# A two-layer tower kernel: FFN sizes, the joined stretch and its semaphores in another order

## The chip, the cores and the metric

The kernel runs on one core of a Trainium2 chip. The metric is the device time of one execution in microseconds (us), median of several runs. The engines are TensorE (PE in the rows; PEld is its weight load), VectorE (DVE), ScalarE (ACT), Pool (POOL) and SyncE (SP), whose queue issues nearly all DMAs. Each engine runs its own instructions in order and waits for others by semaphores.

## The reference, cut to what matters

```python
h = tok(log_dt, Lambda, x, 1024)                    # 32 batches x 128 rows x 1024
h = concatenate([broadcast(cls_tok), h], axis=1)    # 129 rows
h = h + attn(layernorm(h), Wqk, Wqk_b, Wv, Wv_b, Wo, Wo_b)     # 8 heads of 16
h = h + ffn(layernorm(h), W_org, lora_down, lora_up, lora_keys, Wq)
h = h + attn1(layernorm(h), eta)
h = h + ffn1(layernorm(h), gamma, beta, w1, b1, w3, b3)        # int8-like fake quantisation
# ffn: base = x @ W_org.T; q = mean(x, rows) @ Wq.T
#      coeffs = softmax(q @ keys.T / sqrt(128)); x -> down (8 experts of rank 64) -> coeffs -> up
```

## The kernel before

Three phases follow each other: `token_phase` (the first 225 us), `attend_phase` (225 to 673.7 us) and `last_phase` (the rest). At a phase's end all engines meet, Pool clears the phase's semaphores and all meet again: that is `Sems.clear`, whose two lines are 66 (`clear_and_free_semaphores`) and 67 (`all_engine_barrier`). `attend_phase` has two `Sems` objects, `s` and `cl`, which take semaphores as their names first occur.

`attend_phase` has a loop of steps, written out by `unrolled` for every engine: in step i each stage with offset o works on batch i + o. So in step i TensorE projects batch i (`project_q`, `project_k`, `project_v`), scores it, and finishes the output of batch i - 2; ScalarE copies queries and keys (`keys`, line 1136, the "query copy"), exponentiates the scores of batch i - 1 (`exps`, lines 1144 and 1146), takes the high half of batch i - 4 (`high_1`, line 1127); VectorE takes the low half of it (`low_1`, line 1408). ScalarE also rounds quantised weights in odd steps (`integers`, line 1152). Every large operand is split in a high and a low float16 half.

Beside the loop the FFN weights come in, 16 slots of 128 x 1024: `ffn_in` issues the load of slot t in step 2t on SyncE. ScalarE takes each slot's size (`size`, line 1156: the sum of absolute values per row, 1.04 us, and a read of the accumulator); `sizes` has slot t in step t + 18, and slots 14 and 15 follow behind the loop. From the sizes a scale is made for the FFN weights (`class_scale`, `scale`).

The joined stretch stands behind the loop, written by hand for every engine: the last batches' remaining stages (`at(stage, b)`), the class row's attention (`class_values`, line 1004, two instructions a batch; then `aop`, `yc`), the turning of the original weight in eight blocks (`org(kt)`: TensorE turns, ScalarE takes the high half, VectorE the low half, line 1461), the other eight weight tiles (`rest(t)`, line 1467), the router (`qr`, `sr`, `er`, `ct`, `coeft`, lines 1078 to 1097) and the class row's base product (`base(kt)`, lines 1016 to 1018). It ends with a transposing DMA (line 848), for which SyncE waits (line 847) for the seventh `rest`.

## Time and profile before

| what | us |
|---|---|
| median of 3 runs | 1787.42 |
| the runs | 1785.70, 1787.79, 1787.42 |
| profiled execution | 1784.11 |
| its span, first to last instruction | 1782.4 |
| loop, 264.5 to 514 (steps 2 to 24): mean granted clock | 1.00 |
| loop, 514 to 600: mean granted clock | 0.96 |
| joined stretch, 600 to 673.7: mean granted clock | 0.68 |
| last phase, 677.5 to 1780.7: TensorE busy | 1080.7 |

The span is the program from the first to the last instruction of the profiled execution; 1.7 us lie around it. A granted clock of 1.00 is 2.4 GHz, 0.50 is 1.2 GHz. Idle time of an engine costs nothing unless another one waits for it.

### The profile page before, as it was taken

Reading aid. Unit: us, or ns where it says so; the run is one execution under the profiler, and the core shown is the slowest. Engines: PE = TensorE matmul, PEld = TensorE weight load, DVE = VectorE, ACT = ScalarE, POOL = GpSimd, SP = SyncE. Lnnn points to the kernel's source line nnn. Section 1 sums busy time; section 2 is a strip of 40 time slices with the busy share of each in tenths; the row PEclk is TensorE's granted clock in tenths of the full one; section 3 lists DMA queues with packets and bytes.
Section 4 is the critical chain, followed back from the end, with each engine's and each line's share of the span. In section 5 each row is a group of like instructions: output and inputs, shape, how many; then the busy total and the mean of one; then the engine's idle time right before and its main releaser. Section 6 shows DMA issues by size and latency. Waiting matters only on the chain.

```text
span 1782.4 us, 35761 instructions
## 1 busy us (share of the span) xinstructions
PE 1651.1 (93%) x13931; PEld 1084.2 (61%) x13931; DVE 1435.5 (81%) x3037; ACT 815.0 (46%) x1338; POOL 171.7 (10%) x416
## 2 busy tenths in 40 slices
PE   2488889999999998999999999999999999999986
PEld 1377778888887765555565565555655655556532
DVE  7999779999999773778788787887887878878776
ACT  5699658888988540223323233232232332323321
POOL 1000022222222100000000000000000000000000
PEclk7689979999999769999999999999999999999989
DMA  1163658999988464324324234243242342423311
GB/s 50 36 179 95 140 151 231 246 244 243 256 239 216 143 154 110 74 60 88 92 66 106 65 73 103 59 94 82 65 107 64 79 98 62 109 66 67 89 36 39
DMA packets 349052, 203.83 MB, mean 114 GB/s; under 512 B 299360, under 2 KB 321136, under 8 KB 348944
## 3 DMA queue, kind: packets, MB, share of 16 engines
q1 hardware_dynamic: 348640, 202.25, 46.7%
q8 instruction: 69, 1.13, 0.3%
q10 hardware_dynamic: 304, 0.13, 0.1%
q14 instruction: 39, 0.32, 0.1%
HBM read 59.39 MB, written 71.64 MB: 74 GB/s over the span
## 4 chain that ended last, share of the span: by engine, by line
PE 57%; DVE 3%; issue 0%; DMA 0%; ACT 0%; POOL 0%; DVEq 0%; SPq 0%
PE tw_y L1762 6%; PE tw_y L1761 6%; PE tw_y L1760 6%; PE tw_h L1771 6%; PE tw_h L1839 6%; PE tw_ubank L1748 3%; PE tw_ubank L1750 3%; PE tw_ubank L1749 3%; PE tw_y L1827 3%; PE tw_y L1829 3%; PE tw_y L1828 3%; PE tw_r L1807 1%; PE tw_r L1803 1%; PE tw_r L1805 1%; PE tw_gram L1780 1%; PE tw_r L1804 1%
## 5 line engine op out<-in xcount | busy, mean ns | idle before, releaser
L1963 ACT ACTIVATE tw_q<-tw_yb 128x1024 bf16<-128x1024 f32 x32 | 33.8, 1058 | 430.5 <-DVE tw_yb L1658 430.5
L1990 POOL TENSOR_TENSOR tw_s<-tw_v,tw_mhalf 128x1 f32<-128x1 f32 x32 | 48.6, 1519 | 753.5 <-DVE tw_v L1669 753.5
L1839 PE MATMUL tw_h<-w_quant,tw_q2T 128*128 128x512 bf16 x512 | 118.5, 385 | 0.4 <-DMA tw_q2T<-tw_q 0.4
L1771 PE MATMUL tw_h<-w_quant,tw_qT 128*128 128x512 bf16 x512 | 115.7, 379 | 1.5 <-DVE tw_ob L2048 0.9
L1935 ACT ACTIVATE tw_hb<-tw_hb 128x1024 f32<-128x1024 f32 x32 | 33.8, 1057 | 156.8 <-DVE tw_hb L2082 156.8
L270 PE MATMUL tok_out<-w_ffn,tok_g 128*128 128x256 f32 x192 | 66.5, 432 | 37.4 <-DVE w_ffn L418 20.8
L2126 DVE TENSOR_SCALAR tw_sums<-tw_rrs 1x1 f32 (+1 forms) x32 | 4.5, 142 | 117.9 <-PE tw_ubank L1809 117.9
L1827 PE MATMUL tw_y<-w_ffn,tw_uTh 128*128 128x512 f16 x256 | 97.3, 380 | 0.0
L1760 PE MATMUL tw_y<-w_ffn 128*128 128x512 f16 x256 | 97.0, 379 | 0.0
L1761 PE MATMUL tw_y<-w_ffn 128*128 128x512 f16 x256 | 97.0, 379 | 0.0
L1762 PE MATMUL tw_y<-w_ffn 128*128 128x512 f16 x256 | 97.0, 379 | 0.0
L1760 PE MATMUL tw_y<-w_ffn,tw_xT 128*128 128x512 f16 x256 | 97.0, 379 | 0.0
L1761 PE MATMUL tw_y<-w_ffn,tw_xT 128*128 128x512 f16 x256 | 97.0, 379 | 0.0
L1762 PE MATMUL tw_y<-w_ffn,tw_xT 128*128 128x512 f16 x256 | 97.0, 379 | 0.0
L1829 PE MATMUL tw_y<-w_ffn,tw_uTl 128*128 128x512 f16 x256 | 97.0, 379 | 0.0
L1828 PE MATMUL tw_y<-w_ffn,tw_uTh 128*128 128x512 f16 x256 | 97.0, 379 | 0.0
L1748 PE MATMUL tw_ubank<-w_ffn 128*128 128x128 f16 x512 | 87.5, 220 | 2.0 <-DVE tw_read L2181 2.0
L1839 PEld LDWEIGHTS tw_h<-w_quant,tw_q2T 128*128 128x128 bf16 x512 | 50.6, 99 | 62.9 <-issue 3.6
L1771 PEld LDWEIGHTS tw_h<-w_quant,tw_qT 128*128 128x128 bf16 x512 | 49.9, 98 | 62.2 <-DMA tw_qT<-tw_q 2.7
L1749 PE MATMUL tw_ubank<-w_ffn 128*128 128x128 f16 x512 | 87.5, 220 | 0.0
L1750 PE MATMUL tw_ubank<-w_ffn 128*128 128x128 f16 x512 | 87.4, 220 | 0.0
L1748 PE MATMUL tw_ubank<-tw_xT,w_ffn 128*128 128x128 f16 x512 | 86.6, 219 | 0.0
(588 smaller groups left out, 4920.3 us busy)
## 6 DMA issues: line engine op xcount, KB each, us to landing
x_scratch<-tok_st SPq DMA_DIRECT2D x64, 256.0 KB, 4.3
x_scratch<-w_quant SPq DMA_DIRECT2D x32, 512.0 KB, 3.4
xp_scratch<-w_quant SPq DMA_DIRECT2D x32, 512.0 KB, 5.3
tw_x<-x_scratch SPq DMA_DIRECT2D x32, 512.0 KB, 4.6
out<-tw_ob SPq DMA_DIRECT2D x32, 512.0 KB, 5.1
w_quant<-x_scratch SPq DMA_DIRECT2D x19, 512.0 KB, 4.6
w_ffn<-in_L_ffn_w SPq DMA_DIRECT2D x32, 256.0 KB, 4.0
w_ffn<-x_scratch SPq DMA_DIRECT2D x8, 512.0 KB, 4.5
```

The costliest lines, as they stand in the source:

```text
L270: pe.matmul(out[i % 2][:, j, :], g1[i % 4][:, j].rearrange("p a b -> p (a b)"), ee[i % 4][:, j, :], start=True, stop=False)
L1748: pe.matmul(ubank[:, j, :], hi, xT[odd][:, kt, :], start=(kt == 0), stop=False)
L1749: pe.matmul(ubank[:, j, :], hi, xT[odd][:, KT + kt, :], start=False, stop=False)
L1750: last = pe.matmul(ubank[:, j, :], lo, xT[odd][:, kt, :], start=False, stop=(kt == KT - 1))
L1760: pe.matmul(y[:, cols], xT[odd][:, kt, :], hi, start=(kt == 0), stop=False)
L1761: pe.matmul(y[:, cols], xT[odd][:, kt, :], lo, start=False, stop=False)
L1762: pe.matmul(y[:, cols], xT[odd][:, KT + kt, :], hi, start=False, stop=False)
L1771: last = pe.matmul(h[:, cols], qT[:, kt, :], w["w1"][:, kt, cols], start=(kt == 0), stop=(kt == KT - 1))
L1827: pe.matmul(y[:, cols], uTh[:, j, :], hi, start=False, stop=False)
L1828: pe.matmul(y[:, cols], uTh[:, j, :], lo, start=False, stop=False)
L1829: last = pe.matmul(y[:, cols], uTl[:, j, :], hi, start=False, stop=(j == RT - 1))
L1839: last = pe.matmul(h[:, cols], q2T[:, kt, :], w["w3"][:, kt, cols], start=(kt == 0), stop=(kt == KT - 1))
```

## The change

- `sizes` takes slot t in step 2t + 4, so one size in each even step from 4 to 30 and none in an odd step. It waits for its own slot only. The semaphores `org`, `down`, `up` and `up2` become `ffn0` and `ffn1` (slots of even and odd t), and SyncE waits for slot t - 2 before it issues slot t.
- In the joined stretch TensorE takes six class values ahead of the last output and six behind it, then batch 29's mean; before it was ten and the mean ahead of the output. VectorE takes `class_scale` and the low half of batch 29 ahead of the statistics of batch 30.
- The router's steps stand ahead of more of the turned blocks and base tiles on TensorE, ScalarE and VectorE.
- `cl` is no second `Sems` any more but a view of `s` with a prefix, so the phase has one set.

```diff
+class Part:
+
+
+    def __init__(self, sems, prefix):
+        self.sems, self.prefix = sems, prefix
+
+    def __getitem__(self, name):
+        return self.sems[self.prefix + name]
...
-s, cl = Sems(nc, sub, "at"), Sems(nc, sub, "am")
+s = Sems(nc, sub, "at")
+cl = Part(s, "class_")
...
+def landed(t):
+    return 16 * sum(2 if KT <= i < KT + RT else 1 for i in range(t % 2, t + 1, 2))
...
             t = b // 2
+            if t > 1:
+                sp.wait_ge(s[f"ffn{t % 2}"], landed(t - 2))
             if t < KT:
-                sp.dma_start(w["raw_org"][:, t, :], dram["org"][t * P:(t + 1) * P, :]).then_inc(s["org"], 16)
+                sp.dma_start(w["raw_org"][:, t, :], dram["org"][t * P:(t + 1) * P, :]).then_inc(s[f"ffn{t % 2}"], 16)
             elif t < KT + RT:
                 for kt in (2 * (t - KT), 2 * (t - KT) + 1):
                     sp.dma_start(w["raw_down"][:, kt, :].rearrange("p (e r) -> p e r", e=EXPERTS),
                                  dram["down"][:, kt * P:(kt + 1) * P, :].rearrange("e p r -> p e r"))\
-                      .then_inc(s["down"], 16)
+                      .then_inc(s[f"ffn{t % 2}"], 16)
             else:
                 j = t - KT - RT
                 if j > 1:
                     sp.wait_ge(s["x1"], 24 + j)
                 sp.dma_start(w["raw_up"][:, j, :],
                              dram["up"].rearrange("e r o -> (e r) o")[j * P:(j + 1) * P, :])\
-                  .then_inc(s["up" if j < 2 else "up2"], 16)
+                  .then_inc(s[f"ffn{t % 2}"], 16)
...
-        sp.wait_ge(s["org"], 16 * KT)
-        sp.wait_ge(s["down"], 16 * KT)
-        sp.wait_ge(s["up"], 32)
-        sp.wait_ge(s["up2"], 32)
+        sp.wait_ge(s["ffn0"], landed(SLOTS - 2))
+        sp.wait_ge(s["ffn1"], landed(SLOTS - 1))
...
-            if b == B - 3:
-                pe.wait_ge(cl["pc"], 1)
...
         at(turn_o, B - 1)
-        class_values(0, 10)
-        at(mean_x, B - 3)
+        class_values(0, 6)
         at(out_bias, B - 1)
         at(out_a, B - 1)
         at(out_b, B - 1)
+        class_values(6, 12)
+        at(mean_x, B - 3)
         pe.wait_ge(cl["vec"], 1)
         pe.matmul(class1[:, 0:4], onesr, vec, start=True, stop=True).then_inc(cl["spread"], 1)
-        class_values(10, 18)
+        class_values(12, 20)
         at(mean_x, B - 2)
-        class_values(18, B)
+        class_values(20, B)
         org(1)
         pe.wait_ge(cl["scale"], 1)
         pe.wait_ge(cl["aoc"], 1)
...
         for kt in range(KT):
             last = pe.transpose(xlct[:, kt, :], xlc[:, kt * P:(kt + 1) * P], ident[:B, :B])
         last.then_inc(cl["xlct"], 1)
-        org(4)
         pe.wait_ge(cl["meanT"], 1)
         for kt in range(KT):
             last = pe.matmul(m8[:, 32:64], w["wrouter"][:, kt, :], meanT[:, kt, :], start=(kt == 0),
                              stop=(kt == KT - 1))
         last.then_inc(cl["qr"], 1)
-        org(5)
+        org(4)
+        pe.wait_ge(cl["qrs"], 1)
+        pe.matmul(m8[:B, 64:64 + EXPERTS], qr, w["keys"], start=True, stop=True).then_inc(cl["sr"], 1)
         pe.wait_ge(cl["xlcTl"], 1)
         base(0, 1)
-        pe.wait_ge(cl["qrs"], 1)
-        pe.matmul(m8[:B, 64:64 + EXPERTS], qr, w["keys"], start=True, stop=True).then_inc(cl["sr"], 1)
-        base(1, 2)
-        org(6)
-        base(2, 4)
-        org(7)
-        base(4, 6)
+        org(5)
         pe.wait_ge(cl["er"], 1)
         pe.transpose(m8[:EXPERTS, 96:96 + B], er, ident[:B, :B]).then_inc(cl["ct"], 1)
-        base(6, 7)
+        base(1, 2)
         pe.wait_ge(cl["cT"], 1)
         pe.wait_ge(cl["sel"], 2)
         for j in range(RT):
             last = pe.matmul(m8[:, 128 + j * B:128 + (j + 1) * B], sel[:, j, :], ccT, start=True, stop=True)
         last.then_inc(cl["coeft"], 1)
-        base(7, KT)
+        base(2, 3)
+        org(6)
+        base(3, 4)
+        org(7)
+        base(4, KT)
...
         def size(t):
+            act.wait_ge(s[f"ffn{t % 2}"], landed(t))
             after(act, s["size"], t)
             act.activation(junk, w["ffn"][:, 2 + t, :], ACT.Abs, accum_out=topcol[:, t:t + 1]).then_inc(s["size"], 1)
 
         def sizes(b, turn, k):
 
-            if b >= KT + 6:
-                t = b - KT - 6
-                for first, name, count in ((0, "org", KT), (KT, "down", KT), (KT + RT, "up", 2)):
-                    if t == first:
-                        act.wait_ge(s[name], 16 * count)
-                size(t)
+            if k == 0 and turn < SLOTS - 2:
+                size(turn)
...
         rest(2)
         org(2)
-        rest(3)
         org(3)
         act.wait_ge(cl["xlct"], 1)
         act.activation(xlcT, xlct, ACT.Copy).then_inc(cl["xlcT"], 1)
         act.activation(carried["xlcTh"][:], xlct, ACT.Copy, scale=X_SCALE).then_inc(cl["xlcTh"], 1)
+        rest(3)
         org(4)
-        rest(4)
-        org(5)
-        rest(5)
         act.wait_ge(cl["nr"], 1)
         act.activation(er, sr, ACT.Exp, bias=nr, scale=128.0 ** -0.5, accum_out=esum).then_inc(cl["ee"], 1)
+        org(5)
+        rest(4)
         org(6)
+        rest(5)
         org(7)
         rest(6)
...
         at(o_low, B - 1)
-        at(stats_1, B - 2)
         class_scale()
         at(low_1, B - 3)
+        at(stats_1, B - 2)
         at(residual, B - 1)
...
         rest(2)
-        org(2)
         dve.wait_ge(cl["xlcT"], 1)
         go(dve.tensor_tensor(meanT, mean[:], xlcT, ALU.add))
         dve.tensor_scalar(meanT, meanT, 1.0 / KEYS, None, ALU.mult).then_inc(cl["meanT"], 1)
         dve.wait_ge(cl["xlcTh"], 1)
         dve.scalar_tensor_tensor(carried["xlcTl"][:], xlct, X_SCALE, carried["xlcTh"][:], ALU.mult, ALU.subtract)\
            .then_inc(cl["xlcTl"], 1)
-        rest(3)
-        org(3)
-        org(4)
+        org(2)
         dve.wait_ge(cl["qr"], 1)
         dve.tensor_copy(qr, m8[:, 32:64]).then_inc(cl["qrs"], 1)
-        rest(4)
-        org(5)
+        org(3)
         dve.wait_ge(cl["sr"], 1)
         go(dve.tensor_copy(sr, m8[:B, 64:64 + EXPERTS]))
         go(dve.tensor_reduce(mean2, sr, X, ALU.max))
         dve.tensor_scalar(nr, mean2, -(128.0 ** -0.5), None, ALU.mult).then_inc(cl["nr"], 1)
-        rest(5)
+        rest(3)
         dve.wait_ge(cl["ee"], 1)
         go(dve.reciprocal(einv, esum))
         dve.tensor_scalar(er, er, einv, None, ALU.mult).then_inc(cl["er"], 1)
-        org(6)
-        org(7)
+        org(4)
         dve.wait_ge(cl["ct"], 1)
         dve.tensor_copy(ccT, m8[:EXPERTS, 96:96 + B]).then_inc(cl["cT"], 1)
-        rest(6)
+        org(5)
         dve.wait_ge(cl["coeft"], 1)
         dve.tensor_scalar(carried["coef"][:], m8[:, 128:128 + RT * B].rearrange("p (j b) -> p j b", j=RT),
                           U_SCALE / X_SCALE, None, ALU.mult)
+        rest(4)
+        org(6)
+        rest(5)
+        org(7)
+        rest(6)
         rest(7)
```

Four places in the order of instructions. Line numbers after the change are some 8 to 13 higher.

ScalarE in the loop, before, the end of an odd step past step 18: the copy of rounded weights (L1152), the normalisation of batch i - 3 (L1121), a size (L1156) and then the exponentials (L1144, L1146).

```order
L1152 ACTIVATE w_ffn<-w_ffn 128x1024
L1121 ACTIVATE w_quant<-w_quant,at_nb,at_rstd 128x1024
L1156 ACTIVATE w_ffn,at_topcol<-w_ffn 128x1024
L1144 ACTIVATE w_small<-w_small 128x8
L1146 ACTIVATE w_small<-at_scores,at_ntop 128x128 x8
L1127 ACTIVATE w_quant<-w_quant 128x1024
```

After, the end of an odd step:

```order
L1164 ACTIVATE w_ffn<-w_ffn 128x1024
L1133 ACTIVATE w_quant<-w_quant,at_nb,at_rstd 128x1024
L1156 ACTIVATE w_small<-w_small 128x8
L1158 ACTIVATE w_small<-at_scores,at_ntop 128x128 x8
L1139 ACTIVATE w_quant<-w_quant 128x1024
```

After, the end of the even step behind it:

```order
L1123 ACTIVATE w_quant<-at_xl 128x1024
L1133 ACTIVATE w_quant<-w_quant,at_nb,at_rstd 128x1024
L1169 ACTIVATE w_ffn,at_topcol<-w_ffn 128x1024
L1156 ACTIVATE w_small<-w_small 128x8
L1158 ACTIVATE w_small<-at_scores,at_ntop 128x128 x8
L1139 ACTIVATE w_quant<-w_quant 128x1024
```

The size has left the odd step and stands in the even one only, which has no copy of rounded weights.

TensorE in the joined stretch, before, behind the turned class row: turned block 4, the router's first matmul (L1078), block 5, the first base tile (L1016 to L1018, twice), the router's second matmul (L1085).

```order
L994 MATMUL at_scores<-ident,w_ffn 128x128 x8
L1078 MATMUL at_small<-at_xT,w_small 128x32 x8
L994 MATMUL at_big<-ident,w_ffn 128x128 x8
L1016 MATMUL at_y<-w_ffn,c_xlcTh 32x512
L1017 MATMUL at_y<-w_ffn,c_xlcTh 32x512
L1018 MATMUL at_y<-w_ffn,c_xlcTl 32x512
L1016 MATMUL at_y<-w_ffn,c_xlcTh 32x512
L1017 MATMUL at_y<-w_ffn,c_xlcTh 32x512
L1018 MATMUL at_y<-w_ffn,c_xlcTl 32x512
L1085 MATMUL at_small<-w_keys,at_wpair 32x8
```

After (first matmul L1090, second L1095, third L1100, a turned block L1006, base tile L1028 to L1030):

```order
L1090 MATMUL at_small<-at_xT,w_small 128x32 x8
L1006 MATMUL at_scores<-ident,w_ffn 128x128 x8
L1095 MATMUL at_small<-w_keys,at_wpair 32x8
L1028 MATMUL at_y<-w_ffn,c_xlcTh 32x512
L1029 MATMUL at_y<-w_ffn,c_xlcTh 32x512
L1030 MATMUL at_y<-w_ffn,c_xlcTl 32x512
L1028 MATMUL at_y<-w_ffn,c_xlcTh 32x512
L1029 MATMUL at_y<-w_ffn,c_xlcTh 32x512
L1030 MATMUL at_y<-w_ffn,c_xlcTl 32x512
L1006 MATMUL at_big<-ident,w_ffn 128x128 x8
L1100 MATMUL at_small<-ident,at_wpair 8x32
```

The router's first matmul stands ahead of block 4, the second ahead of the first base tile, and the third, which before came behind block 7, right behind block 5.

VectorE at the end of the stretch, before, from the router's last softmax step on: low halves of turned blocks (L1461), low halves of the remaining tiles (L1467, the first of the two is the seventh), the router's coefficients (L1577), the class row (L1581).

```order
L1570 TENSOR_SCALAR at_wpair<-at_wpair 32x8
L1461 SCALAR_TENSOR_TENSOR w_ffn<-at_scores,c_scale,w_ffn 128x8x128
L1461 SCALAR_TENSOR_TENSOR w_ffn<-at_big,c_scale,w_ffn 128x8x128
L1574 COPY at_wpair<-at_small 8x32
L1467 SCALAR_TENSOR_TENSOR w_ffn<-w_ffn,c_scale 128x1024
L1577 TENSOR_SCALAR c_coef<-at_small 128x128
L1467 SCALAR_TENSOR_TENSOR w_ffn<-w_ffn,c_scale 128x1024
L1581 SCALAR_TENSOR_TENSOR c_room<-at_y,c_scale,c_room 32x1024
```

After (L1469 a turned block, L1475 a remaining tile, L1580 the coefficients):

```order
L1574 TENSOR_SCALAR at_wpair<-at_wpair 32x8
L1469 SCALAR_TENSOR_TENSOR w_ffn<-at_scores,c_scale,w_ffn 128x8x128
L1577 COPY at_wpair<-at_small 8x32
L1469 SCALAR_TENSOR_TENSOR w_ffn<-at_big,c_scale,w_ffn 128x8x128
L1580 TENSOR_SCALAR c_coef<-at_small 128x128
L1475 SCALAR_TENSOR_TENSOR w_ffn<-w_ffn,c_scale 128x1024
L1469 SCALAR_TENSOR_TENSOR w_ffn<-at_scores,c_scale,w_ffn 128x8x128
L1475 SCALAR_TENSOR_TENSOR w_ffn<-w_ffn,c_scale 128x1024
L1469 SCALAR_TENSOR_TENSOR w_ffn<-at_big,c_scale,w_ffn 128x8x128
L1475 SCALAR_TENSOR_TENSOR w_ffn<-w_ffn,c_scale 128x1024 x2
L1589 SCALAR_TENSOR_TENSOR c_room<-at_y,c_scale,c_room 32x1024
```

Four remaining tiles and two blocks now stand behind the coefficients; the seventh tile comes right behind block 7.

Pool at the end of the second phase, before: the clears of line 66.

```order
L1284 TENSOR_TENSOR at_wpair<-at_wpair,w_mhalf 32x1
L742 UNCONDITIONAL_BRANCH
L66 ISA x13
L1983 UNCONDITIONAL_BRANCH
L1985 MEMSET tw_mhalf 128x1
```

After:

```order
L1292 TENSOR_TENSOR at_wpair<-at_wpair,w_mhalf 32x1
L755 UNCONDITIONAL_BRANCH
L66 ISA
L1991 UNCONDITIONAL_BRANCH
L1993 MEMSET tw_mhalf 128x1
```

Thirteen clears become one. At the end of the last phase four become one in the same way.

## Rows read from the trace of the kernel before

**Rows 1.** The page: busy us, share, instructions of an engine.

```profile
PE 1651.1 (93%) x13931; PEld 1084.2 (61%) x13931; DVE 1435.5 (81%) x3037; ACT 815.0 (46%) x1338; POOL 171.7 (10%) x416
```

**Rows 2.** Windows: stretch, length, busy (xcount) by engine, clock, DMA, GB/s.

```profile
600.00:673.70 73.70, 63.52 (x340) 45.41 (x339) 50.22 (x101) 31.48 (x43) 7.96 (x18) 0.68 0.55 134
...
677.50:1780.70 1103.20, 1080.68 (x8603) 611.96 (x8603) 842.42 (x1805) 308.39 (x452) 68.20 (x67) 0.99 0.34 78
```

**Rows 3.** ScalarE timeline, query copies: start, duration, line, operation, idle before.

```profile
398.33 0.46 ACT L1136 ACTIVATE at_qT<-at_qkv,w_bqk,w_unscale 128x128 f32<-128x128 f32 x1 [0.66 <-PE at_qkv L867]
...
409.54 0.46 ACT L1136 ACTIVATE at_qT<-at_qkv,w_bqk,w_unscale 128x128 f32<-128x128 f32 x1 [0.52 <-PE at_qkv L867]
...
420.63 0.46 ACT L1136 ACTIVATE at_qT<-at_qkv,w_bqk,w_unscale 128x128 f32<-128x128 f32 x1 [0.66 <-PE at_qkv L867]
...
454.37 0.46 ACT L1136 ACTIVATE at_qT<-at_qkv,w_bqk,w_unscale 128x128 f32<-128x128 f32 x1 [0.53 <-PE at_qkv L867]
...
465.46 0.46 ACT L1136 ACTIVATE at_qT<-at_qkv,w_bqk,w_unscale 128x128 f32<-128x128 f32 x1 [0.23 <-PE at_qkv L867]
...
476.99 0.46 ACT L1136 ACTIVATE at_qT<-at_qkv,w_bqk,w_unscale 128x128 f32<-128x128 f32 x1 [0.53 <-PE at_qkv L867]
...
510.70 0.46 ACT L1136 ACTIVATE at_qT<-at_qkv,w_bqk,w_unscale 128x128 f32<-128x128 f32 x1 [0.23 <-PE at_qkv L867]
...
523.52 0.46 ACT L1136 ACTIVATE at_qT<-at_qkv,w_bqk,w_unscale 128x128 f32<-128x128 f32 x1 [1.14 <-PE at_qkv L867]
...
580.76 0.46 ACT L1136 ACTIVATE at_qT<-at_qkv,w_bqk,w_unscale 128x128 f32<-128x128 f32 x1 [0.43 <-PE at_qkv L867]
```

**Rows 4.** ScalarE's waits in a pair without sizes: total, times, longest.

```profile
ACT w_small L1144 <- DVE at_ntop L1445: 2.4, 2, 1.9
```

**Rows 5.** ScalarE timeline, ends of steps 20 and 21.

```profile
473.24 0.22 ACT L1144 ACTIVATE w_small<-w_small 128x8 f32<-128x8 f32 x1 [1.16 <-DVE at_ntop L1445]
...
483.62 1.04 ACT L1156 ACTIVATE w_ffn<-w_ffn 128x1024 bf16<-128x1024 f32 x1
...
484.66 0.20 ACT L1144 ACTIVATE w_small<-w_small 128x8 f32<-128x8 f32 x1
```

**Rows 6.** VectorE timeline, the low half of batch 16.

```profile
465.27 1.22 DVE L1408 TENSOR_TENSOR w_quant<-w_quant 128x1024 f16<-128x1024 f32 x1 [0.22 <-ACT w_quant L1127]
```

**Rows 7.** Windows inside step 24, columns as in rows 2.

```profile
515.00:518.00 3.00, 3.00 (x20) 2.08 (x19) 2.42 (x9) 2.31 (x4) 1.15 (x5) 0.50 0.88 302
```

**Rows 8.** Lines 66, 67 after the first phase: count, ns, starts.

```profile
L66 POOLq DRAIN  x1: 128/128/128, 224.4 to 224.4; - x1
...
L67 SPq EVENT_SEMAPHORE  x1: 17/17/17, 225.1 to 225.1; - x1
```

**Rows 9.** The same two lines after the second phase.

```profile
L66 POOLq DRAIN  x13: 49/70/232, 673.7 to 677.0; - x13
...
L67 SPq EVENT_SEMAPHORE  x2: 17/17/17, 675.1 to 677.4; - x2
```

**Rows 10.** The same two lines after the last phase.

```profile
L66 POOLq DRAIN  x4: 71/74/162, 1780.8 to 1781.9; - x4
...
L67 SPq EVENT_SEMAPHORE  x1: 17/17/17, 1782.4 to 1782.4; - x1
```

**Rows 11.** TensorE timeline: class values 18 to 31, turned block 4.

```profile
630.23 6.12 PE L1004 MATMUL at_scores<-at_wpair,at_vall 128*128 128x8 f32 x28
...
648.69 1.97 PE L994 MATMUL at_scores<-ident,w_ffn 128*128 128x128 f32 x8 [1.71 <-DVE w_ffn L1461]
```

**Rows 12.** VectorE timeline: the low half of turned block 2.

```profile
647.37 1.27 DVE L1461 SCALAR_TENSOR_TENSOR w_ffn<-at_scores,c_scale,w_ffn 128x1024 f16<-128x1024 f32 x1
```

**Rows 13.** Timeline of SyncE's queue: the phase's last transposing DMA.

```profile
668.74 2.01 SPq L848 DMA_TRANSPOSE w_ffn<-xp_scratch  x1
```

**Rows 14.** SyncE's waits, 660 to 678 us: total, times, longest.

```profile
SPq L847 <- DVE w_ffn L1467: 12.7, 1, 12.7
...
SPq L851 <- DMA w_ffn<-xp_scratch: 2.5, 1, 2.5
```

More of the change, by code:

```diff
@@ L987, in org @@
                         if kt == 0:
-                            pe.wait_ge(s["org"], 16 * KT)
+                            pe.wait_ge(s["ffn0"], landed(KT - 2))
+                            pe.wait_ge(s["ffn1"], landed(KT - 1))
                             pe.wait_ge(s["pT"], B)
@@ L1189, in _ @@
                     last.then_inc(cl["ze"], 1)
-                    act.wait_ge(s["up2"], 32)
                     size(SLOTS - 2)
```

## The prediction

> **What bounds the kernel now.** I read the page's first part, then the windows by stage, then single steps on the timelines of ScalarE and VectorE, and last the phase ends. TensorE is busy for 93% of the span [rows 1], and the last phase, 1,103 us that the change doesn't touch, has it busy for 1,081 us at a granted clock of 0.99 [rows 2]. What ends earlier ahead of that phase moves the kernel's end one for one. The change works in three places: the loop of 32 batches, the joined stretch behind it (73.7 us, clock 0.68 [rows 2]), and the clearing of semaphores at phase ends.
>
> **Loop: sizes in even steps.** ScalarE's query copy marks each step. A pair without sizes takes 420.63 - 398.33 = 22.30 us: 11.21 for even step 14, 11.09 for odd step 15 [rows 3]. Before, a size runs in every step from 18 on. In the ten steps from 20 to 29 the marks go from 465.46 to 580.76, 115.30 us, where five clean pairs make 111.50. So 3.80 us are lost. Two causes make that up.
>
> First, queueing. In a clean pair ScalarE waits 1.9 us for VectorE in the even step and 0.5 in the odd one (2.4 in two waits, the longest 1.9) [rows 4]. The odd step also carries the copy that rounds the quantised weights. A size holds the engine 1.04 us: from 483.62 to 484.66 in step 21, where the exponentials then start with no wait left, while in even step 20, with a size just ahead, 1.16 us of wait still stood [rows 5]. So a size fits in the even step's wait and not in the odd one's. What is late then is the high half of the next even step, VectorE waits 0.22 us for it [rows 6], and step 20 takes 476.99 - 465.46 = 11.53 us, 0.32 over the clean one. Five even steps (20 to 28) at 0.31 are 1.5 us. An odd step behind an even one with a size is clean: step 19 takes 465.46 - 454.37 = 11.09 [rows 3], with size 0 alone in step 18.
>
> Second, the clock. Step 24 takes 523.52 - 510.70 = 12.82 us [rows 3]; in 515 to 518 the granted clock is 0.50, that is 1.2 GHz instead of 2.4, although TensorE has waited only for tenths of a microsecond before it [rows 7]. Against 11.53 that is 1.29 us, of which the next step gives 0.16 back. Step 26 is the same: 3.80 - 1.54 leaves 2.26 for two falls, 1.13 each.
>
> After the change sizes 0 to 13 stand in even steps 4 to 30, none in an odd one. I take both parts: **-3.8 us**. The eight pairs from step 4 to 19 have no such fall, so I hold the late even step for the condition of the falls. The bounds are -1.5 (the falls stay) and -6 (two more falls that the median runs may have, below, go as well). SyncE now waits for the load two pairs back before it issues the next; that load is over 40 us old, so it costs nothing. Size t is taken two pairs' worth of work, four steps, after its load is issued, which is also ample.
>
> The Trainium skill (TensorE: Matmul & The Clock Gate, section "Loop structure matters more than you think") holds long DMA waits for what takes the clock down and says that VectorE's copies out of PSUM between groups don't. The row at 515 us speaks against it, since no long wait stands there; by that rule the falls have nothing to do with the sizes and the loop would give 1.5 us.
>
> **Joined stretch: order of TensorE and VectorE.** Moving batch 29's mean and four class values behind the last output brings that output 2.5 us forward: ten batches of class values before it become six, and a batch takes two instructions, 6.12/28 x 2 = 0.44 us, so four are 1.75, and the mean with its short wait is the rest. The scale of the class row then is ready 1 to 1.5 us earlier. But nothing starts earlier for it on the path: TensorE has the same work in another order up to the end of the class values at 636.35 [rows 11], without a gap, and the class row's attention hangs on that end. **0.**
>
> Then the router. Before, TensorE waits 1.71 us at turned block 4 [rows 11] for block 2's low half, 1.27 us on VectorE [rows 12]. The changed order takes the scaled mean ahead of that low half and the router's matmul ahead of block 4, so the gap shrinks to about 1.71 - 1.27 + 0.65 for the mean's own two operations and latency, 1.1 us, and TensorE ends 0.6 us earlier. It is not TensorE that ends the phase, however. SyncE waits for the seventh remaining weight tile (12.7 us), issues a transposing DMA of 2.01 us at 668.74 and waits 2.5 for it to land, so to 673.3 [rows 13, 14]. That seventh tile is moved back: in the new order it stands behind turned block 7, whose matmuls now come behind the two router steps. Going through the queue with 1.27 per VectorE tile I get it at the same 668.6: 0.6 earlier from the gap, some 0.65 later by one router step ahead of block 7. **0**, with -3 and +3 as bounds: -1.7 if the whole gap goes, +1.3 if one tile more is late on VectorE, and 1.5 either way for the clock, as 0.02 to 0.03 of clock over 63.5 busy us [rows 2].
>
> **One set of semaphores.** Two sets of the second phase were taken in turns, so their numbers lie in 13 pieces, and Pool clears them in 13 operations with two barriers: 673.7 to 677.4, 3.7 us [rows 9]. The last phase's set lies in four pieces, 1780.8 to 1782.4, 1.6 us [rows 10]. In the changed program each is one clear and one barrier. After the first phase just that takes 224.4 to 225.1, 0.7 us [rows 8]. All engines wait meanwhile, so nothing hides it: **-3.0** and **-0.9 us**. For both together the bounds are -2, if a clear over more semaphores takes longer, and -5: TensorE's idle time before the last phase is 3 us shorter, and one fall's price of 1.1 us may go with it.
>
> **Sum.** -3.8 + 0 - 3.0 - 0.9 = -7.7 us. The profiled execution took 1784.11 (span 1782.4 and 1.7 around it), so 1776.4 there. It stands 3.3 us under the median 1787.42 of three runs between 1785.7 and 1787.79. On the median: 1787.42 - 7.7 = 1779.7.
>
> **Rivals.**
> The falls aren't cured, or fall elsewhere: the gain is 7.7 - 2.3 = 5.4, 1782.0. For it: they come in two of some 14 pairs only, and the clock also falls in the stretch behind. Beside it the skill's page on the clock gate (section "What's actually happening") says that where the clock changes differs between runs of one kernel; only repeated runs can show that here.
> Quicker: the median's extra 3.3 us are falls of the same sort, or the stretch and the start of the last phase run more at the full clock: -10.5, so 1776.9. Against it: nothing in one profile shows it.
> The joining or the router order doesn't do what it says: clears as long as before per semaphore, or the last transposing DMA 3 us later, -3.8 to -4.7, about 1783.
> Slower: the even steps' denser ScalarE makes the clock fall in each of the 14 pairs. At 1.13 each that is 15.8 less the two of before, +13.6 - 1.5 - 3.9 = +8.2, 1795.6. It decides from seven falls more on for no gain, ten for slower. Against it: step 18, an even step with a size, went without.
>
> **How the numbers follow.** Forecast 0.50; falls stay 0.18 (1782.0); quicker 0.16 (1776.9); joining or router fails 0.12 (about 1783, half of it over the bound below); slower 0.04. Runs of one kernel lie some 1 to 2 us about their median, so the range goes from 1.7 under the quicker case to 1.4 over the failing one: 1775.2 to 1784.4. A measurement can tell some 0.2%, 3.6 us, from no change, so faster means under 1783.8: 0.86; same 0.10; slower 0.04.
>
> **What would show it.** Query copies of steps 20 to 29 should span 111.5 us and no window between 265 and 600 us should have a clock under 0.9. Between the last transposing DMA's landing and TensorE's first matmul of the last phase 1.2 us should pass instead of 4.2, with one range clear at each of the two phase ends. The stretch from the last step to that landing should keep its length within 1 us. I am wrong if falls recur in the loop, if the stretch grows by over 3 us, or if the single clears take over 1.5 us.

## The result and the profile after

| | kernel before | changed kernel |
|---|---|---|
| median, same chip | 1786.56 us (6 runs, 1780.32 to 1789.02) | 1769.75 us (6 runs, 1768.16 to 1772.99) |
| profiled execution | 1784.11 | 1772.99 |
| its span | 1782.4 | 1771.3 |
| its mean granted clock | 0.951 | 0.955 |

The ratio is 0.9915, 95% interval 0.9898 to 0.9931. The forecast was 1779.7 us, 7.7 under its base, in a range from 1775.2 to 1784.4: the direction was right, the size less than half of the 16.8 us between the two medians, and the result lies below the range. Two later comparisons on other chips, against 28 and 11 runs of the kernel before, put the gain at 12.7 us (9.6 to 15.5) and 12.8 us (10.7 to 15.1).

Windows of the changed kernel (loop and last phase; columns as in [rows 2], whose last row the second one answers):

```profile
264.50:590.00 325.50, 318.00 (x3989) 265.28 (x3987) 306.41 (x761) 282.01 (x566) 79.54 (x278) 1.00 0.93 242
669.00:1769.60 1100.60, 1074.75 (x8539) 611.75 (x8603) 842.53 (x1805) 308.39 (x452) 68.20 (x67) 0.99 0.34 79
```

The loop now holds the full clock throughout, where steps 24 and 26 fell before [rows 7].

The query copies on ScalarE's timeline, steps 20, 24, 25 and 30, which answer to [rows 3]:

```profile
464.21 0.46 ACT L1148 ACTIVATE at_qT<-at_qkv,w_bqk,w_unscale 128x128 f32<-128x128 f32 x1 [0.66 <-PE at_qkv L880]
...
508.80 0.46 ACT L1148 ACTIVATE at_qT<-at_qkv,w_bqk,w_unscale 128x128 f32<-128x128 f32 x1 [0.66 <-PE at_qkv L880]
...
520.02 0.46 ACT L1148 ACTIVATE at_qT<-at_qkv,w_bqk,w_unscale 128x128 f32<-128x128 f32 x1 [0.53 <-PE at_qkv L880]
...
575.70 0.46 ACT L1148 ACTIVATE at_qT<-at_qkv,w_bqk,w_unscale 128x128 f32<-128x128 f32 x1 [0.66 <-PE at_qkv L880]
```

From step 20 to step 30, 575.70 - 464.21 = 111.49 us, where 115.30 stood. Step 24, 12.82 before, takes 11.22.

Lines 66 and 67 after the second phase (they answer to [rows 9]):

```profile
L66 POOLq DRAIN  x1: 255/255/255, 667.6 to 667.6; - x1
L66 POOLq EVENT_SEMAPHORE_RANGE_CLEAR  x1: 759/759/759, 667.9 to 667.9; - x1
...
L67 SPq EVENT_SEMAPHORE  x1: 17/17/17, 668.9 to 668.9; - x1
```

One clear, 667.6 to 668.9, 1.3 us instead of 3.7; the clear itself holds Pool for 0.76 us. The clear after the first phase, in the kernel before, is shorter:

```profile
L66 POOLq EVENT_SEMAPHORE_RANGE_CLEAR  x1: 309/309/309, 224.6 to 224.6; - x1
```

After the last phase ([rows 10] before; columns the same):

```profile
L66 POOLq DRAIN  x1: 208/208/208, 1770.1 to 1770.1; - x1
L66 POOLq EVENT_SEMAPHORE_RANGE_CLEAR  x1: 612/612/612, 1770.4 to 1770.4; - x1
```

1770.1 to 1771.2, 1.1 us instead of 1.6. The router's first matmul on TensorE's timeline, where [rows 11] had the wait of 1.71, and the last transposing DMA on SyncE's queue (for [rows 13]):

```profile
642.98 3.33 PE L1090 MATMUL at_small<-at_xT,w_small 128*128 128x32 f32 x16 [1.26 <-DVE at_xT L1559]
```

```profile
662.71 2.01 SPq L861 DMA_TRANSPOSE w_ffn<-xp_scratch  x1
```

To see where the 11.1 us between the two spans went, five marks divide a span: the query copy of step 5, that of step 31, the end of the last class value on TensorE, the issue of the last transposing DMA, TensorE's first matmul of the last phase. The difference by stage is 1.2 (up to step 5, where executions differ by up to 8 us), 4.0 (the loop), 0.6 and 0.2 (the stretch), 2.5 (DMA issue to last phase), and 2.6 in the last phase. The table has all profiles of this study, in us:

| kernel | to step 5 | loop to step 31 | to class values' end | to last DMA | to last phase | last phase | span |
|---|---|---|---|---|---|---|---|
| before | 298.0 | 293.8 | 44.5 | 32.4 | 8.8 | 1104.9 | 1782.4 |
| b1_before | 293.9 | 293.7 | 44.5 | 32.4 | 8.7 | 1104.9 | 1778.3 |
| b2_before | 298.2 | 295.9 | 44.5 | 32.4 | 8.8 | 1104.8 | 1784.6 |
| e1_sizes | 296.7 | 289.7 | 44.8 | 32.6 | 8.7 | 1105.0 | 1777.5 |
| s1_sizes | 298.2 | 289.7 | 44.7 | 32.8 | 8.7 | 1105.0 | 1779.1 |
| s2_sizes | 299.0 | 289.7 | 44.5 | 32.0 | 8.6 | 1104.9 | 1778.7 |
| f1_odd | 298.2 | 307.7 | 44.5 | 32.2 | 8.6 | 1104.9 | 1796.2 |
| e2_join | 297.8 | 293.7 | 44.5 | 32.4 | 6.3 | 1102.0 | 1776.8 |
| f2_mean | 295.9 | 293.9 | 43.6 | 33.0 | 8.7 | 1100.2 | 1775.2 |
| f3_router | 297.4 | 293.8 | 44.5 | 31.5 | 8.9 | 1101.6 | 1777.7 |
| e3_order | 298.2 | 292.6 | 41.0 | 32.2 | 8.8 | 1098.6 | 1771.4 |
| u1_nosizes | 298.5 | 293.8 | 43.6 | 32.1 | 6.3 | 1104.6 | 1778.9 |
| u3_noorder | 295.9 | 289.9 | 44.8 | 32.6 | 6.5 | 1099.5 | 1769.0 |
| changed | 296.8 | 289.8 | 43.9 | 32.2 | 6.3 | 1102.3 | 1771.3 |
| e4_all | 299.0 | 289.7 | 41.2 | 30.9 | 6.4 | 1102.5 | 1769.7 |
| a2_all | 301.6 | 289.9 | 43.8 | 32.2 | 6.3 | 1102.3 | 1776.0 |
| g1_dense | 296.8 | 289.9 | 40.8 | 31.5 | 6.3 | 1101.8 | 1767.2 |
| g2_dense | 299.1 | 289.9 | 44.9 | 32.3 | 6.3 | 1098.4 | 1770.8 |

### The profile page after: what moved, and what is told of

Read it like the earlier page. It is cut to its first block, busy times and chain, and to the rows that moved or that the text cites. A ratio compares the mean times of both kernels' runs of the same rounds, so it can differ in the third digit from the quotient of the medians.

```text
span 1771.3 us, 35668 instructions
## 1 busy us (share of the span) xinstructions
PE 1640.1 (93%) x13867; PEld 1080.0 (61%) x13931; DVE 1434.9 (81%) x3037; ACT 815.7 (46%) x1338; POOL 170.3 (10%) x416
## 4 chain that ended last, share of the span: by engine, by line
PE 58%; DVE 3%; issue 1%; DMA 0%; ACT 0%; POOL 0%; DVEq 0%; SPq 0%
PE tw_y L1769 6%; PE tw_y L1770 6%; PE tw_y L1768 6%; PE tw_h L1779 6%; PE tw_h L1847 6%; PE tw_ubank L1756 3%; PE tw_ubank L1757 3%; PE tw_ubank L1758 3%; PE tw_y L1835 3%; PE tw_y L1837 3%; PE tw_y L1836 3%; PE tw_r L1815 1%; PE tw_r L1811 1%; PE tw_gram L1788 1%; PE tw_r L1813 1%; PE tw_gram L1789 1%
## 5 line engine op out<-in xcount | busy, mean ns | idle before, releaser
L1779 PE MATMUL tw_h<-w_quant,tw_qT 128*128 128x512 bf16 x481 | 109.2, 379 | 4.6 <-DMA tw_qT<-tw_q 2.2
L1847 PE MATMUL tw_h<-w_quant,tw_q2T 128*128 128x512 bf16 x481 | 110.4, 382 | 1.8 <-issue 0.2
```

The source lines that it names most:

```text
L1779: last = pe.matmul(h[:, cols], qT[:, kt, :], w["w1"][:, kt, cols], start=(kt == 0), stop=(kt == KT - 1))
L1847: last = pe.matmul(h[:, cols], q2T[:, kt, :], w["w3"][:, kt, cols], start=(kt == 0), stop=(kt == KT - 1))
```

## The experiments

Theory A: the recorded terms, the loop's loss and the single clears, with the order at nothing. Theory B: the order brings something too, and TensorE's clock comes back in stages that the change leaves alone. The change was first cut into its three parts. Medians and ratios are against the kernel before on the same chip.

**Sizes alone** (with SyncE's and the semaphores' edits that belong to it):

```diff
-            if b >= KT + 6:
-                t = b - KT - 6
...
+            if k == 0 and turn < SLOTS - 2:
+                size(turn)
```

> The kernel before with one part of the change alone: sizes 0 to 13 in even steps from 4 on, with the semaphores of their loads. Theory A (the terms of the prediction are right, and what is missing are TensorE clock falls that ordinary executions of the kernel before have and its profiled one had not): 3.8 us less by the steps 20 to 29 (111.5 us instead of 115.3), and in the timed rounds clearly more than that, 7 to 12 us less, and less spread from run to run. Theory B (the order of the joined stretch brings the missing 9 us): about 3.8 us less in the timed rounds too. Theory C (the single clears bring it): also 3.8 us.

Measured: 1777.48 us against 1782.83, ratio 0.9965 (0.9952 to 0.9978), so 6.2 us (3.9 to 8.6), under theory A's 7 to 12 and over the others' 3.8. In the table, behind step 5, only the loop differs by more than 0.3 us: 289.7 for 293.8.

**One set of semaphores alone:**

```diff
-s, cl = Sems(nc, sub, "at"), Sems(nc, sub, "am")
+s = Sems(nc, sub, "at")
+cl = Part(s, "class_")
```

> The kernel before with the two semaphore sets of the second phase made one, and nothing else. Theory A and B: 13 clears become one and four become one, 2.9 us less by the two phase ends (2.4 and 0.5, as the profile after the change has them), at most 4. Theory C: 8 us or more less, for instance since the last phase starts at the full clock.

Measured: 1779.70, ratio 0.9981 (0.9968 to 0.9993), 3.4 us. The gap ahead of the last phase is 6.3 instead of 8.8, and the last phase takes 1102.0 instead of 1104.9, of which the joined clear at its end is 0.5.

**The new order alone:**

```diff
-        class_values(0, 10)
-        at(mean_x, B - 3)
+        class_values(0, 6)
...
-        org(4)
         pe.wait_ge(cl["meanT"], 1)
...
-        org(5)
+        org(4)
```

> The kernel before with the order of the joined stretch alone (batch 29's mean behind the last output, router ahead of base tiles, on TensorE, VectorE and ScalarE), sizes and semaphores as before. Theory A: 0 to 1.5 us less. Theory B: 6 us or more less. Theory C: 0.

Measured: 1777.83, ratio 0.9977 (0.9956 to 0.9999), 4.1 us with 12 runs as wide as 1771.25 to 1788.42, between the theories' 1.5 and 6. A window of its stretch, columns as in [rows 2]:

```profile
614.30:617.70 3.40, 3.40 (x22) 2.17 (x21) 2.41 (x14) 0.28 (x1) 0.00 (x0) 0.97 0.35 142
```

The 13.7 us ahead of it and the 20.5 us behind it have a granted clock of 0.51. So for 3.4 us inside the half clock TensorE runs at the full one, and the class values end after 41.0 us instead of 44.5. The first profile of the changed kernel has no such window; its clock is at half all the way:

```profile
595.60:636.40 40.80, 38.94 (x192) 29.87 (x192) 28.12 (x67) 17.78 (x25) 6.00 (x17) 0.50 0.50 138
```

**The changed kernel again**, beside its parts:

> The changed kernel once more, beside the three parts on one chip. All theories: 15 to 18 us less than before. The parts e1 to e3 should sum up to it within 2 us if they don't help each other. Its profile should have steps 20 to 29 in 111.5 us again; if the missing time lies in clock falls that come and go, the profile's falls behind the loop will lie elsewhere than in the first profile of the changed kernel.

Measured: 1770.44, ratio 0.9929 (0.9913 to 0.9946), 12.7 us. The parts give 6.2 + 3.4 + 4.1 = 13.7, so within the intervals they add up; the 15 to 18 us expected didn't come again. This profile has a full-clock window (class values after 41.2 us), where the first one of the same kernel had none.

The next runs took the sizes and the order apart further.

**Sizes in odd steps** (one character of the kernel above):

```diff
-            if k == 0 and turn < SLOTS - 2:
+            if k == 1 and turn < SLOTS - 2:
```

> The kernel before with sizes 0 to 13 in the odd steps 5 to 31 instead of the even ones (loads and their semaphores as in the change). Theory A (a size in an odd step delays the even step behind it by 0.31 us and brings clock falls of 1.13 us each): the even steps behind take 11.53 us where no fall comes, so 13 x 0.31 = 4.0 us of delay instead of 1.5, and falls in more pairs, so it is slower than the even-step version by 4 us plus 1.1 for each fall, 4 to 14 us. Theory B (only the number of sizes late in the loop matters, or the falls have nothing to do with sizes): even steps as before the change or 11.2, no falls in the pairs ahead of step 20, and within 2 us of the even-step version.

Measured: 1788.59 against 1785.89, ratio 1.0019 (1.0005 to 1.0032). As many sizes, one step later, are some 9.6 us worse than in even steps (ratio 1.0019 for 0.9965), within theory A's 4 to 14. Its profile (the slowest of its 12 runs) has the clock down in eight short windows, and in one long one:

```profile
313.70:323.90 10.20, 10.20 (x64) 8.46 (x62) 7.09 (x19) 4.38 (x12) 1.12 (x4) 0.50 0.70 199
```

ScalarE's query copies there, steps 6 and 7:

```profile
309.28 0.46 ACT L1139 ACTIVATE at_qT<-at_qkv,w_bqk,w_unscale 128x128 f32<-128x128 f32 x1 [0.22 <-PE at_qkv L869]
325.38 0.46 ACT L1139 ACTIVATE at_qT<-at_qkv,w_bqk,w_unscale 128x128 f32<-128x128 f32 x1 [4.59 <-PE at_qkv L869]
```

16.1 us for step 6. An even step behind an odd size without a fall takes 11.5 there (copies at 336.30 and 347.79), the late even step of [rows 3]. So the size's place makes the even step late, and the falls stand in late even steps. A late even step of either kernel has a wait of TensorE that a clean one lacks, at the bias of the output. In the kernel before, step 24:

```profile
513.38 0.60 PE L952 MATMUL at_y<-at_bo,at_ones 3*128 3x512 bf16 x2 [0.28 <-DVE at_aoTl L1412]
```

It is the longest wait ahead of the fall, which the row of [rows 7] has from about 515 on; in step 24 of the changed kernel TensorE comes to the same line without a wait. But the same wait stands in steps 20 and 22 of the kernel before, which have no fall. Of its five late even steps two have one, of the thirteen in the one profile with sizes in odd steps nine. So in steps 5 to 31 falls come in late steps only, and not in all of them; what picks the steps is open.

**Class values, mean and output alone:**

```diff
-            if b == B - 3:
-                pe.wait_ge(cl["pc"], 1)
...
-        class_values(0, 10)
-        at(mean_x, B - 3)
+        class_values(0, 6)
...
-        at(stats_1, B - 2)
         class_scale()
         at(low_1, B - 3)
+        at(stats_1, B - 2)
```

> The kernel before with the first half of the new order alone: batch 29's mean and four class values behind the last output on TensorE, class scale and low half of batch 29 ahead of the statistics of batch 30 on VectorE. Theory A (the order helps by letting TensorE's clock come back for a while in the joined stretch, since the output's matmuls of 512 columns stand elsewhere among the class values of 8): the profile either shows a window at the full clock between the last step and the end of the class values, which then come 3.4 us earlier, or none and then under 0.7; the timed rounds show 1 to 4 us less and a wide spread. Theory B (the router's part brings the order's gain): 0.

Measured: 1781.65, ratio 0.9985 (0.9972 to 0.9998), 2.7 us. The class values end 0.9 us earlier (43.6 for 44.5), without any full-clock window. A row of the kernel before, TensorE's timeline, the mean of batch 29:

```profile
621.38 0.19 PE L936 MATMUL at_qkv<-at_ones,w_quant 128*128 128x1 f16 x1 [0.19 <-DVE w_quant L1408]
```

TensorE waited there for VectorE's low half, and for some tenths twice more up to 629.8; the new order has its work ready at all three places. The last DMA comes 0.6 later after them, so the stretch keeps 0.3.

**Router alone:**

```diff
-        org(4)
         pe.wait_ge(cl["meanT"], 1)
...
-        org(5)
+        org(4)
+        pe.wait_ge(cl["qrs"], 1)
```

> The kernel before with the second half of the new order alone: the router ahead of turned blocks and base tiles on TensorE, ScalarE and VectorE. Theory A: the last transposing DMA is issued within 0.5 us of before, measured from the end of the class values, and the timed rounds show 0 to 1 us less. Theory B: 3 to 4 us less.

Measured: 1780.79, ratio 0.9984 (0.9967 to 1.0), 2.9 us, between the two theories. The last DMA comes 0.9 us sooner after the class values (31.5 for 32.4). Both halves gain more in the timing than their stretch shows (0.3 and 0.9), and their profiles have a shorter last phase, 1100.2 and 1101.6 for 1104.9.

**The output ahead of nearly all class values**, on top of the change, to see whether the full-clock window can be held:

```diff
-                        if first == 0:
+                        if end == 0:
...
-        class_values(0, 6)
+        class_values(0, 0)
...
-        class_values(6, 12)
+        class_values(0, 12)
```

> The changed kernel with the last output straight behind the transposes of batch 31: all class values behind it, none ahead (before ten, in the change six). Theory A: the dense matmuls (turned block 0, then bias and output with 512 columns) stand together for some 6 us, so the clock comes back more often than in the changed kernel: the class values end 41.1 us or less after the last step's query copy (43.9 and 41.2 in two profiles of the changed kernel), 0 to 3 us less in the timed rounds. Theory B (the order's gain isn't the clock): within 0.5 us of the changed kernel.

Measured: 1769.95, ratio 0.9920 (0.9903 to 0.9938), 14.3 us, with a full-clock window at 615.4 to 618.8. That looked like a better kernel than the changed one, so a second version of it was run beside it, with two kernels that each leave one part out.

> The changed kernel with the sizes left in their old steps: joined set and new order alone. By the recorded terms this gives 2.9 us (two single clears) and nothing for the order: ratio 0.9984. If the order is worth the 3.4 us of class values at full clock that one profile showed, 6.3 us: 0.9965. In the profile: two falls of the clock in steps 20 to 29, marks from step 21 to 31 at 114.9, and gap to the last phase's first matmul 6.3.

Joined set and order, sizes as before: 1778.63 against 1784.68, ratio 0.9965 (0.9952 to 0.9978), 6.2 us.

> Even-step sizes and joined set without the new order. If the order is worth nothing this is the whole change: 0.9929. If the parts add up (3.8 + 2.9 = 6.7) and the order is worth some 4 to 6 by itself, it stays at 0.9962. In the profile: marks 111.2, gap 6.3, last transposing DMA as late after the class values as before (32.4), one turned clock piece of 37 us in the stretch.

Sizes and joined set, order as before: 1772.73, ratio 0.9938 (0.9925 to 0.9950), 11.1 us.

> The changed kernel again, on the chip of the kernels beside it: 12.5 us under the kernel before, 0.9930, as on two chips already. The difference to the kernel without sizes is the sizes' worth inside the change: 3.8 us if the loop is all, 6 or more if falls elsewhere go with them.

The changed kernel: 1771.21, ratio 0.9928 (0.9915 to 0.9940), 12.8 us. Inside the change the sizes are worth 12.8 - 6.2 = 6.6 us and the order 12.8 - 11.1 = 1.7. Each gain here has an interval of some 2.3 us to either side and each kernel five runs, so the 1.7 can't be told from nothing.

> The changed kernel with the last output ahead of nearly all class values, again, beside the changed kernel on one chip. If a full-clock window in the class values is bound to what stands ahead of them, it comes in this profile too and gives 3 us over the changed kernel: 0.9912. If it comes and goes between executions, the two are the same within 1 us.

The output ahead again: 1772.88, ratio 0.9940 (0.9928 to 0.9953), and no full-clock window (44.9). But this is not the same kernel: it lacks the edit from `first == 0` to `end == 0`. So the two matmuls that open the class values, which run once in the first version (g1_dense), stand in this one (g2_dense) twice, ahead of the output and again behind it:

```profile
617.37 1.22 PE L1013 MATMUL at_scores<-at_wpair 1*128 1x256 f32 x2
```

That is about the 1.0 us by which its class values end later than the changed kernel's (43.9). The run is therefore no repetition of the first, and whether the output ahead gains anything is open: 14.3 us (11.1 to 17.3) against the changed kernel's 12.7 and 12.8 shows no difference. That the full-clock window comes and goes between executions is shown by the changed kernel itself, with one in three profiles. No version of this study is shown to beat the changed kernel.

**What is the sizes' worth beyond the loop's 4 us?** Two more profiles on each side, one of them with timing.

> The kernel before again, for one more profile. Loop theory: steps 20 to 31 lose 3.6 us in every profile, in two falls of the clock at steps 24 and 26 and in the late even steps; if executions differ there, a third or fourth fall shows (115.9 or 117 from step 21 to 31 in place of 114.9).

> The kernel before once more: as its sister run, 114.9 from step 21 to 31 with two falls if the loop is the same in every execution; the last phase anywhere from 1098.6 to 1105 by its clock near the end.

> The sizes in even steps alone, again, for one more profile: 111.2 from step 21 to 31, no fall. If the 2.5 us beyond the loop are real and lie in one stage, that stage is shorter here than in the kernel before beside it by this much: the start up to step 4 (298.0), the stretch (44.6) or the last phase (1104.9).

> The same kernel once more, timed: 6 us under the kernel before on this chip (0.9965) if the first comparison holds, 3.8 to 4 (0.9978) if only the loop's loss goes and the rest was chance.

Measured: b1_before 1779.96 and b2_before 1786.32 (one run each), s1_sizes 1780.82 (one run), s2_sizes 1777.61 against 1784.47, ratio 0.9960 (0.9946 to 0.9975), 7.1 us. b1_before has the two falls of [rows 7]. b2_before has four, at steps 20, 22, 24 and 26; its window of the first:

```profile
469.70:472.90 3.20, 3.20 (x24) 2.48 (x22) 2.44 (x8) 2.47 (x4) 1.31 (x6) 0.52 0.97 293
```

and its query copies of steps 20 and 21:

```profile
465.55 0.46 ACT L1136 ACTIVATE at_qT<-at_qkv,w_bqk,w_unscale 128x128 f32<-128x128 f32 x1 [0.22 <-PE at_qkv L867]
...
478.38 0.46 ACT L1136 ACTIVATE at_qT<-at_qkv,w_bqk,w_unscale 128x128 f32<-128x128 f32 x1 [0.84 <-PE at_qkv L867]
```

Step 20 takes 12.83 us, where [rows 3] has 11.53, and the loop 295.9 instead of 293.8. No profile of a kernel with sizes in even steps has a fall between steps 5 and 31 (nine of nine). Of the eight with the sizes as before, six have two, b2_before four and e3_order one (its loop 292.6). So the edit saves 4.1 us of an execution with two falls and 6.2 of one with four. The timed gains are 6.2 us (3.9 to 8.6) and 7.1 (4.5 to 9.6). Four falls in many of the timed runs would explain them, but six of eight profiles have two; what the timing has beyond 4.1 us is traced to no stage.

The other stage that differs is the last phase, whose code, up to the clears at its end, no kernel here touches. For most of its length it runs alike. A copy on ScalarE, in the kernel before and in the changed kernel:

```profile
1721.78 0.26 ACT L1952 ACTIVATE tw_pTh<-tw_gram 128x128 f16<-128x128 f32 x1
```

```profile
1713.47 0.26 ACT L1960 ACTIVATE tw_pTh<-tw_gram 128x128 f16<-128x128 f32 x1
```

Counted from the phase's first matmul (677.52 and 669.02) that is 1044.3 and 1044.5 us, and over all profiles this copy comes 1.2 us earlier to 0.2 later than in the kernel before, in f3_router alone 2.0 later. The windows from it to the end, in the kernel before, the changed kernel, and the one with sizes and joined set only (columns as in [rows 2]):

```profile
1721.80:1782.40 60.60, 45.41 (x209) 18.56 (x209) 39.49 (x62) 9.32 (x14) 2.98 (x2) 0.85 0.12 33
```

```profile
1713.50:1771.30 57.80, 42.64 (x206) 18.12 (x209) 39.49 (x62) 9.31 (x14) 2.98 (x2) 0.87 0.13 35
```

```profile
1713.50:1769.00 55.50, 40.73 (x206) 17.71 (x209) 39.70 (x62) 9.38 (x14) 2.98 (x2) 0.91 0.14 36
```

So the difference arises in the last 60 us: they take 60.6, 57.8 and 55.5 us at a granted clock of 0.85, 0.87 and 0.91, and the whole phase 1104.9, 1102.3 and 1099.5 (0.5 us of it is the joined clear). All seven profiles with the old stretch and the old clears show 1104.8 to 1105.0; the eleven with a new order or a joined set show 1098.4 to 1104.6, 1101.3 on average. The 1104.6 is u1_nosizes, which has both; with the 0.5 of its shorter clear added back that is the old length, so neither edit is sure to bring the gain. The changed kernel's three profiles agree (1102.3 to 1102.5). e2_join alters nothing but the clears, and has 2.4 us less beside the clear's own 0.5. What ties the end of this phase to what stands ahead of it is open.

## Why the prediction came out as it did

**Sizes, -3.8: right in the profile, perhaps too small in the timing.** The marks were to span 111.5 us and span 111.49; no window of the loop has a clock under 0.9. The single edit removes the falls and the single step back to odd steps brings more of them, so the late even step is a condition, as forecast, though not every late step has a fall. The size was read off one execution with two falls. The bound of -6, "two more falls that the median runs may have", is what b2_before shows; the timed worth is 6.2 and 7.1, with intervals down to 3.9 and 4.5. The rivals "falls not cured" and "slower" are out.

The Trainium skill (TensorE: Matmul & The Clock Gate, section "Loop structure matters more than you think") holds long DMA waits for the cause; here a size moved by one step on ScalarE, with the same DMAs, brings the falls or takes them away, and the longest wait of TensorE ahead of the fall in step 24 is 0.28 us. Its section "What's actually happening" says that the place of the changes differs between runs, and with two falls in one execution of the kernel before and four in another the traces agree.

**Order, 0: a step that failed.** "TensorE has the same work in another order ..., without a gap" was wrong by three small waits, 0.9 us by the marks; the row read for it was that of class values, not the mean's. The last DMA I had unmoved moves by -0.9 with the router alone, +0.6 with the other half and -0.2 with both. The gap at the router is 1.26 us, forecast 1.1. Three of eight profiles with the new class values (e3_order, e4_all, g1_dense) save some 2.8 us more by a full-clock window, none of the ten others. Their stretch is 3.7 to 4.8 us shorter, past the bound of -3 that one case for the clock had seemed to cover. By the marks without such a window the order gives 0.8 us. Timed alone it gives 4.1 (0.2 to 7.8), inside the change 1.7, which may be nothing.

**One set, -3.9: the mechanism right, the size 1 us too large by its rows.** One clear and one barrier at each end, as said; but the clear itself takes 0.76 and 0.61 us for the larger sets, where the first phase's, with 0.31, was taken as the price. 2.4 and 0.5, so 2.9 together, inside the bounds of -2 and -5.

**The last phase, untouched and so taken at nothing: the step that failed in every profile of the changed kernel.** "The last phase ... that the change doesn't touch. What ends earlier ahead of that phase moves the kernel's end one for one" missed 2.1, 1.9 and 2.1 us in the changed kernel's three profiles (2.6, 2.4 and 2.6 less the 0.5 of the clear), and anything from nothing to 6.3 in the other eight with a new order or a joined set. The quicker rival named it, with the stretch, and gave it 0.16 on the ground that one profile shows nothing of it. Nor could a second have shown it: the kernel before has 1104.8 to 1104.9 there in all three.

**Sum.** For the changed kernel: loop 4.1 to 6.2, stretch 0.8 or 0.9 in two profiles and 4.8 in the one with a full-clock window, clears 2.9, last phase 1.9 to 2.1. That is 9.9 to 12.1 us without the window and 13.7 to 15.8 with it; 12.7 and 12.8 are measured. The forecast missed the result by 1779.7 - 1769.75 = 10 us: 5 of them are these terms (12.7 for 7.7), some 3 the base, since the kernel before had medians of 1782.83, 1785.89, 1784.68 and 1784.47 over 28, 29, 11 and 17 runs where the forecast started at 1787.42, and 2 are this comparison's changed kernel, which lies that much under 1784.5 - 12.7.

**The range** rested on "some 1 to 2 us about their median", read off three runs; the 28 runs of the kernel before lie from 5.6 under to 5.2 us over theirs. And the chances for faster add up to 0.50 + 0.18 + 0.16 and half of the failing case's 0.12, so 0.90, where 0.86 stands.

## What to carry to other kernels

Put a side job of an engine into the step where that engine already waits, and count its price in the steps that run late behind it; in this kernel a step late by 0.3 us cost another 1.1 where TensorE's clock fell with it. A phase whose code is untouched isn't untouched in time: where its profile has windows at half clock, give them a term with a bound. Take semaphores from one set, so that one clear ends a phase, and give that clear a bound: 0.31 us at one phase end was 0.61 and 0.76 at the others. Take the base from more than three runs where runs spread over 10 us.

## What was not expected of the hardware

- Executions of one kernel differ in whole falls of the clock: 2 or 4 in the loop of the kernel before, 2.1 us apart.
- The last phase took 1104.8 to 1105.0 us in seven profiles and up to 6.5 us less in eleven others (0.5 of it a shorter clear), of the same instructions otherwise. In the three compared the difference arises in its last 60 us, with the clock there at 0.85, 0.87 or 0.91.
- In a step where the clock fell to half, the longest wait of TensorE ahead of it was 0.28 us.
- One clear of a range of semaphores took 0.31, 0.61 or 0.76 us at the three phase ends, and 13 clears with their two barriers took 3.7 us.
